# The routing's logits by VectorE in place of TensorE

**Trace summary.** How to read it: one execution, slowest core, us unless ns; L and a number is a source line. 1 busy time by engine, 2 the same in 40 slices (tenths; PEclk the granted TensorE clock), 3 DMA queues, 4 the chain that set the end, 5 groups by cost and what they waited for, 6 DMA issues and landing times.

```text
span 901.4 us, 38836 instructions
## 1 busy us (share of the span) xinstructions
PE 842.8 (93%) x14337; PEld 560.6 (62%) x14338; DVE 525.1 (58%) x1637; ACT 609.6 (68%) x643; POOL 293.7 (33%) x524
## 2 busy tenths in 40 slices
PE   5889999999999999999999999999999999929893
PEld 3556666666666666666666666666666666618793
DVE  6346666666666666666666666666666666342231
ACT  1667777777777777777777777777777777804452
POOL 3222233333223333333222333332233332223664
PEclk9899999999999999999999999999999999968997
DMA  7655666666556666655556666655666665847760
GB/s 175 147 135 142 140 148 145 141 150 136 138 132 141 146 147 137 148 132 138 134 135 145 147 142 145 149 134 137 132 143 147 145 140 132 204 150 212 201 184 27
DMA packets 145327, 130.78 MB, mean 145 GB/s; under 512 B 66754, under 2 KB 131341, under 8 KB 145164
## 3 DMA queue, kind: packets, MB, share of 16 engines
q1 hardware_dynamic: 138900, 121.53, 57.7%
q0 software_dynamic: 3136, 5.08, 2.1%
q10 hardware_dynamic: 3256, 3.74, 1.6%
HBM read 41.24 MB, written 8.68 MB: 55 GB/s over the span
## 4 chain that ended last, share of the span: by engine, by line
PE 63%; DVE 12%; issue 10%; SPq 5%; DMA 4%; POOL 4%; DVEq 1%; POOLq 0%; ACT 0%; ACTq 0%
PE ps L1205 20%; PE ps L1166 15%; PE ps L1096 10%; PE ps L1115 8%; DVE arena L689 3%; POOL out_x L414 2%; PE ps L1129 2%; PE ps L1122 1%; DVE arena L696 1%; PE ps L1107 1%; DVE arena L710 1%; POOL arena L411 1%; DVE y_s L770 1%; SPq L429 1%; PE ps L1147 1%
## 5 line engine op out<-in xcount | busy, mean ns | idle before, releaser
L558 ACT ACTIVATE arena<-ps 128x1200 f32<-128x1200 f32 x512 | 571.5, 1169 | 213.5 <-PE ps L1166 213.3
L1205 PE MATMUL ps<-arena 128*17 128x200 f32 x6144 | 311.7, 336 | 0.0
L1205 PEld LDWEIGHTS ps<-arena 128*17 128x17 f32 x6144 | 154.4, 97 | 143.6 <-issue 79.0
L1166 PE MATMUL ps<-arena 64*128 64x100 bf16 x6144 | 193.7, 205 | 7.1 <-DMA arena<-arena 5.2
L1166 PEld LDWEIGHTS ps<-arena 64*128 64x128 bf16 x6144 | 154.5, 94 | 54.6 <-issue 25.2
L309 POOL TENSOR_TENSOR arena<-arena 128x512 bf16<-128x512 f32 (+1 forms) x96 | 108.4, 1129 | 114.8 <-DVE arena L696 114.7
L1115 PE MATMUL ps<-wv_s,arena 128*128 128x128 f32 (+1 forms) x768 | 116.2, 291 | 0.0
L680 DVE CAST arena<-ps 128x512 bf16<-128x512 f32 (+1 forms) x96 | 63.3, 659 | 90.8 <-PE ps L1096 88.9
L1096 PE MATMUL ps<-arena,wk_s 128*128 128x512 f32 (+1 forms) x192 | 106.3, 637 | 7.0 <-DMA arena<-in_ctxT 7.0
L353 POOL DMA_INDIRECT y_dram<-row,slot_i x32 | 33.9, 1061 | 210.7 <-DVE slot_i L812 193.1
L710 DVE COPY arena<-ps 128x512 f32<-128x512 f32 (+1 forms) x96 | 62.1, 647 | 67.0 <-PE ps L1115 59.8
(11 more groups left out here) (116 smaller groups left out, 632.3 us busy)
## 6 DMA issues: line engine op xcount, KB each, us to landing
arena<-arena SPq DMA_DIRECT2D x192, 192.0 KB, 3.7
arena<-arena SPq DMA_DIRECT2D x192, 169.0 KB
arena<-in_ctxT SPq DMA_DIRECT2D x64, 256.0 KB, 3.8
arena<-arena SPq DMA_DIRECT2D x380, 25.0 KB, 1.9
arena<-in_ctxT SPq DMA_DIRECT2D x32, 210.0 KB, 2.4
arena<-in_pack SPq DMA_DIRECT2D x20, 259.0 KB, 2.8
arena<-y_dram SPq DMA_DIRECT2D x32, 128.5 KB, 2.9
arena<-in_pack ACTq DMA_DIRECT2D x12, 259.0 KB, 3.4
```

Of the source, the lines that this page charges most:

```text
L558: nc.scalar.activation(probs[u % PSLOTS], ps[:, r:r + UB, 0:4 * N], ACT.Exp, scale=SCALE)\
L1166: return nc.tensor.matmul(ps[:, bank, c * N:(c + 1) * N], ks[t // HT][rows, j, t % HT * P:(t % HT + 1) * P], qs[t // HT][rows, j, :], star ...
L1205: last = nc.tensor.matmul(ps[q:q + VW, O_BANK, c:c + 2 * N], va[:, t, p, :], probs[u % PSLOTS][:, k, i * 2 * N:(i + 1) * 2 * N], start=(t ...
```

**Starting point.**

| What | Before |
|---|---|
| median of 3 runs | 903.29 us |
| profiled execution | 903.2 us, span 901.4 us |
| TensorE matmul (PE) busy | 842.8 us, 93% |
| VectorE (DVE) busy | 525.1 us, 58% |
| ScalarE (ACT) busy | 609.6 us, 68% |
| from 400 to 600 us: PE, DVE busy; granted clock | 198.75 us, 129.60 us; 1.00 |
| R0's transpose, R1's product, mean of one | 305 ns, 243 ns |
| VectorE's copy of the transpose, mean of one | 262 ns |
| VectorE's sum of 64 elements to 8 | 207 ns |
| VectorE's wait for the third key chunk, from 500 to 526 us | 1.31 us |

**Computes.**

```python
x = x + xattn(layernorm(x), ctx)              # (32, 100, 128); 16 heads of 8
y = layernorm(x)
logits = y @ centroids.T                      # (3200, 128) x (128, 8)
assign = argmax(logits, axis=-1)
out = x + y + W2[assign] @ relu(W1[assign] @ layernorm(y) + b1[assign]) + b2[assign]
```

**Modification.** The centroids are repeated for all 100 rows when they are loaded (100 x 8 x 128 in place of 128 x 8). VectorE multiplies the rows with them in one instruction, at the place where it copied the transpose, and sums over the 128 features at the head of `choose`. R0 and R1 are gone from TensorE's jobs. The logits are in SBUF, no longer in the auxiliary bank. VectorE now waits for the centroids ahead of the loop, where TensorE did.

```diff
-JOBS = ["K0", "OT", "OX", "V2", "O", "K1", "V0", "R0", "K2", "V1", "R1", "Q", "R2"]
+JOBS = ["K0", "OT", "OX", "V2", "O", "K1", "V0", "K2", "V1", "Q", "R2"]
...
-        cent_s = sb("cent_s", [D, E])
+        cent_s = sb("cent_s", [N, E, D])
...
-            def take_yT(n):
-                dve.wait_ge(aux_ps, n + 1)
-                nc.vector.tensor_copy(yT[:, :], ps[:, AUX_BANK, 0:N]).then_inc(aux_free, 1)
-
-            def choose(b, link, n):
-
-                lg = ps[0:N, AUX_BANK, 0:E]
-                dve.wait_ge(aux_ps, n + 1)
-                link(nc.vector.tensor_reduce(lmax[:, :], lg, AX.X, ALU.max))
-                nc.vector.tensor_scalar(leq[:, :], lg, lmax[:, :], None, ALU.is_equal).then_inc(aux_free, 1)
-                dve.wait_ge(aux_free, n + 1)
+            def centroid_products(link):
+
+                link.count(nc.vector.tensor_tensor(y_cent[:, :, :], y_s[:, :].unsqueeze(1).to_broadcast([N, E, D]),
+                                                   cent_s[:, :, :], ALU.mult))
+
+            def choose(link):
+
+                link.meet()
+                link(nc.vector.tensor_reduce(logit[:, :], y_cent[:, :, :], AX.X, ALU.add))
+                link(nc.vector.tensor_reduce(lmax[:, :], logit[:, :], AX.X, ALU.max))
+                link(nc.vector.tensor_scalar(leq[:, :], logit[:, :], lmax[:, :], None, ALU.is_equal))
...
                 if previous:
-                    take_yT(job(b, "R0", kind))
+                    centroid_products(rlink)
...
-                    choose(b - 1, rlink, job(b, "R1", kind))
+                    choose(rlink)
...
-            def rowsT(b, n):
-                pe.wait_ge(aux_free, n)
-                pe.wait_ge(r_norm, b + 1)
-                nc.tensor.transpose(ps[:, AUX_BANK, 0:N], y_s[:, :], ident_s[0:N, 0:N]).then_inc(aux_ps, 1)
-
-            def logits(n):
-
-                pe.wait_ge(aux_free, n)
-                nc.tensor.matmul(ps[0:N, AUX_BANK, 0:E], yT[:, :], cent_s[:, :], start=True, stop=True).then_inc(aux_ps, 1)
...
-        "centT": lay(np.asarray(L0_ffn_centroids).T),
+        "cent": lay(np.broadcast_to(np.asarray(L0_ffn_centroids), (N, E, D))),
```

More of the change, by code:

```diff
@@ L73 @@
 O_BANK, AUX_BANK = 6, 7
-JOBS = ["K0", "OT", "OX", "V2", "O", "K1", "V0", "R0", "K2", "V1", "R1", "Q", "R2"]
-SLOT = {"K0": 0, "OT": 2, "OX": 3, "T": 3, "V2": 4, "O": 5, "K1": 6, "V0": 8, "R0": 9, "K2": 10, "V1": 12, "R1": 13,
-        "Q": 14, "R2": 15}
+JOBS = ["K0", "OT", "OX", "V2", "O", "K1", "V0", "K2", "V1", "Q", "R2"]
+SLOT = {"K0": 0, "OT": 2, "OX": 3, "T": 3, "V2": 4, "O": 5, "K1": 6, "V0": 8, "K2": 10, "V1": 12, "Q": 14, "R2": 15}
 EARLY_BANK = {"K0": 0, "K1": 1, "K2": 2, "V0": 3, "V1": 4}
@@ L90 @@
     "last": [n for n in JOBS if n[0] in "OR" or n == "V2"],
-    "after": ["OT", "OX", "O", "B0", "R0", "R1", "R2"],
-    "again": ["T", "Q", "O", "R0", "R1", "R2"],
+    "after": ["OT", "OX", "O", "B0", "R2"],
+    "again": ["T", "Q", "O", "R2"],
 }
@@ L122, with build @@
 ARENA = 22116
-def build(nc, x, ctxT, wqT, wkT, wvT, woT, bo, centT, pack, w2, b2, ident, rank, headmask, lower, ids, first_row,
+def build(nc, x, ctxT, wqT, wkT, wvT, woT, bo, cent, pack, w2, b2, ident, rank, headmask, lower, ids, first_row,
           prefix, tile_row, pad_row, out):
@@ L161, in build @@
         y_stats, y_mv, y_var, y_rstd = (sb(n, [N, w]) for n, w in (("y_stats", 6), ("y_mv", 2), ("y_var", 1), ("y_rstd", 1)))
-        x1_s, y_s, yT = sb("x1_s", [N, D]), sb("y_s", [N, D]), sb("yT", [D, N])
+        x1_s, y_s = sb("x1_s", [N, D]), sb("y_s", [N, D])
+        y_cent, logit = sb("y_cent", [N, E, D]), sb("logit", [N, E])
         lmax, lfirst, slot_f = (sb(n, [N, 1]) for n in ("lmax", "lfirst", "slot_f"))
@@ L231, in build @@
                   ("wq", wq_s[:, :], wqT), ("wv", wv_s[:, :], wvT), ("bo", bo_s[:, :], bo),
-                  ("wo", wo_s[:, :], woT), ("cent", cent_s[:, :], centT), ("lower", lower_s[:, :, :], lower),
+                  ("wo", wo_s[:, :], woT), ("cent", cent_s[:, :, :], cent), ("lower", lower_s[:, :, :], lower),
                   ("rank", rank_s[:, :], rank), ("run", run[:, :], first_row),
@@ L271, in build @@
         f_T_ps, f_T, f_h_ps, f_hid, f_y_ps, f_half, f_o_done = sems("f_T_ps f_T f_h_ps f_hid f_y_ps f_half f_o_done")
-        X_STEPS, R_STEPS, Q_STEPS, O_STEPS = 2, 8, 2, 3
+        X_STEPS, R_STEPS, Q_STEPS, O_STEPS = 2, 11, 2, 3
         block = stack.enter_context(nc.Block())
@@ L280, in __init__, with count @@
                 self.eng, self.s, self.i, self.per, self.n = eng, s, i, per, 0
-            def __call__(self, ins):
+            def count(self, ins):
                 self.n += 1
@@ L285, in __call__, with meet @@
                 ins.then_inc(self.s, 1)
+            def meet(self):
                 self.eng.wait_ge(self.s, self.i * self.per + self.n)
+            def __call__(self, ins):
+                self.count(ins)
+                self.meet()
         @block.gpsimd
@@ L921, in _ @@
             batch(0, 0, "first")
-            for name in ("x1", "rank", "run"):
+            for name in ("x1", "rank", "run", "cent"):
                 dve.wait_ge(loaded[name], 16)
@@ L938, in _ @@
             row_norm(B - 1, rlink)
-            take_yT(job(B, "R0", "after"))
+            centroid_products(rlink)
             y_variance()
-            choose(B - 1, rlink, job(B, "R1", "after"))
+            choose(rlink)
             y_norm(B - 1, 1)
@@ L1040, in _ @@
                         row_norm(again, rlink)
-                        take_yT(job(b, "R0", "again"))
+                        centroid_products(rlink)
                         y_variance()
-                        choose(again, rlink, job(b, "R1", "again"))
+                        choose(rlink)
                         y_norm(again, par)
@@ L1234, in beside @@
                             output(n)
[L1235 to L1238, removed]
                         else:
@@ L1271, in _ @@
             batch(0, "first")
-            for name in ("wo", "cent", "lower"):
+            for name in ("wo", "lower"):
                 pe.wait_ge(loaded[name], 16)
@@ L1283, in _ @@
             nc.tensor.transpose(ps[0:1, AUX_BANK, 0:N], ok_col[:, :], ident_s[0:N, 0:N]).then_inc(aux_ps, 1)
-            rowsT(B - 1, job(B, "R0", "after"))
-            logits(job(B, "R1", "after"))
             ranks(B - 1, job(B, "R2", "after"))
@@ L1335, in _ @@
                         nc.tensor.matmul(ps[0:N, AUX_BANK, 0:D], g_oT, wo_s[:, :], start=True, stop=True).then_inc(aux_ps, 1)
-                        rowsT(again, job(b, "R0", "again"))
-                        logits(job(b, "R1", "again"))
                         ranks(again, job(b, "R2", "again"))
```

**Forecast.** TensorE was taken to set the pace, at 24.0 us a batch. About 0.2 us more per batch, some 6 us over 29 batches, plus 1 to 2 us of drain, gave 910 us, between 899 and 916.

**Effect.** The edit cost 1.2% of the run time.

The change makes the kernel slower: 914.69 us, the median of 4 runs (914.38 to 915.19), against 903.24 us before (4 runs). The ratio is 1.0124, with a 95% interval of 1.0107 to 1.0141. The forecast was 910 us, between 899 and 916.

A forecast was written before the change was run, and what follows sets the result against it.

The forecast's parts named there:

- TensorE's two jobs were on the path: On TensorE, the removed transpose (0.30 us) and product (0.27 us) both lie on the chain of waits.
- the 17 us that the prediction gave if nothing followed: Over 32 batches, the gain from taking the transpose and product off TensorE, if nothing followed: about 17 us.
- The product is hidden: VectorE's added product, about 1.2 us, fits where VectorE waits 1.31 us for the third key chunk.
- The sum is late: VectorE's 1.2 us sum before the choice makes values to ranks about 4.1 us against TensorE's 3.35: some 0.75 us lost.
- The net per batch: Per batch TensorE loses some 0.75 us and saves 0.57: about 0.2 us more, some 6 us over 29 batches.
- The drain: Behind the last batch, where nothing overlaps the sum, the change adds 1 to 2 us.
- The strongest way to the other side: Sum overlaps neighbours or takes half its time: wait about 0.15 us, 0.4 us kept per batch, 891 us; faster: chance 0.15.

**Why the prediction was right.**

**The main cause.** The sum of 1,024 elements (1.22 us) stood on VectorE between the copy of the value chunk and the emptying of the query bank, and TensorE can't start the ranks before that. It waited there 0.87 us in each of 29 batches, 25.3 us in all, which is more than the removed transpose and product gave, some 0.65 us per batch. With the sum cut to 64 elements and all else kept, the kernel took 886.27 us; with the whole sum moved ahead of the value copy, in exchange with a normalization, 887.79 us; with the change as it is, 914.69 us.

**TensorE's two jobs were on the path: right.** The prediction took 0.30 us for the transpose and 0.27 us for the product, 0.57 us per batch. With the wait away, a middle batch took 23.27 us with the moved sum and 23.29 us with the short one, against 23.93 before: 0.64 to 0.66 us. The excess lies at the transpose: from the start of the weighted values ahead of it to that of the scores behind it TensorE took 498.86 - 497.32 = 1.54 us before, and 512.39 - 511.25 = 1.14 with the moved sum, 0.40 us less where 0.30 was counted. No run leaves out VectorE's product and sum as well, so what the two jobs are worth alone is read from these two kernels. The whole gain, 903.2 - 887.8 = 15.4 us with all work kept, comes near the 17 us that the prediction gave if nothing followed.

**The product is hidden: right.** It took 1.19 us and went into VectorE's gap before the third key chunk, which shrank from 1.31 us to 0.28. The kernel with the short sum still had it whole, and was 1.9% faster than before the change.

**The sum is late: right, and undersized.** The prediction put about 4.1 us from the end of the values to the ranks, where TensorE has work for 3.35: a loss of some 0.75 us. The trace has 4.26 us. The sum was estimated at 1.2 us and took 1.22; the choice and the first two query steps were put at 1.65 us and took 1.70. The prediction's terms add to 1.14 + 1.2 + 1.65 = 3.99, so that it left some 0.1 us for the hand-overs, and these took 0.20: 0.12 between the bias addition and the sum, 0.03 behind the sum, 0.05 from VectorE to TensorE. TensorE's 3.35 us were counted between modelled ends; to the recorded start of the ranks its work is 520.23 - 516.95 = 3.28 in the run with the moved sum, from 515.79 + 1.16 = 516.95 on. Between starts, TensorE took 516.45 - 511.02 = 5.43 us from the values to the ranks, and 520.23 - 515.79 = 4.44 with the sum moved. The sum's place costs 0.99 us per batch, not 0.75.

**The net per batch: right in direction, low in size.** Forecast 0.75 - 0.57, about 0.2 us more; measured 24.27 - 23.93 = 0.34, which is the loss of 0.99 less the 0.65 saved. The wait of 0.87 us shows less than the 0.99 because it counts from the modelled end of the matmul before.

**Drain and start.** The drain was put at 1 to 2 us; the way from the last output copy to the expert table grew from 11.3 to 12.6 us. The term that the prediction left out was the start: the repeated centroids are 400 KB in place of 4 KB, loaded ahead of the second batch's operands, and the first output copy came at 54.4 us in place of 51.6. TensorE's wait for a context chunk from 20 to 62 us grew with it, before and after:

```profile
PE ps L1096 <- DMA arena<-in_ctxT: 2.1, 1, 2.1
PE ps L1102 <- DMA arena<-in_ctxT: 5.1, 1, 5.1
```

With the short sum and with the moved one, where nothing changes ahead of the first output copy, that copy came at 53.5 and 53.6 us and the wait was 4.9 and 4.7. With the load moved behind the second batch's operands the copy came at 52.4 and the wait was 3.3. So 1 to 2 us are the load's, each start being that of one execution, and the rest of the 2.8 us is not settled. (That run as a whole took 922.56 us, since VectorE's wait for the centroids stood ahead of the next batch's keys.) The start and the low batch loss are why the time is 4.7 us above the forecast.

**Where the profiled 11.8 us lie.** Start 2.8; from the first to the last output copy 748.3 - 740.2 = 8.1; drain 1.3; the expert phase gives back 0.4. The sum is 11.8.

**The strongest way to the other side** was that the sum overlaps its neighbours or takes half its time. It didn't, at 1,220 ns. But the time forecast for that case, 891 us, is close to the 886 to 888 us that the kernel takes once the sum is out of the way.

The Trainium skill's page "VectorE: DVE Perf Modes", in "The TRN2 errata", gives (N + 151) / 0.96 ns for an fp32 `tensor_tensor` addition; an estimate by that page is 1,224 ns at 1,024 elements. The product, a `tensor_tensor` multiplication, measured 1,194 ns: the trace agrees within 3%. The sum along the features, another instruction, took 1,220 ns.

**What to carry to other kernels.**

When two engines hand one buffer to and fro, work moved to the idle one is free only in the gaps before its hand-overs; add up the stretch from the last thing that it receives to the next thing that it must give back, hand-overs included, and compare that with what the other engine has to do meanwhile. Here the same product and sum gave 1.2% more time or 1.8% less, by where the sum stood in the order. And a larger constant needs both its load and the wait for it in the right place: with VectorE's wait for it at the head of the loop, a later load cost TensorE one wait of 7.2 us.

**What the runs showed of the hardware.**

GpSimd's addition of one column, 189 ns before, took 1,146 ns when it met VectorE's product. GpSimd's timeline after:

```profile
507.92 1.14 POOL L345 TENSOR_TENSOR y_var<-y_mv,eps_s 100x1 f32<-100x1 f32 x1 [0.54 <-DVE y_mv L783]
509.14 0.55 POOL L347 TENSOR_TENSOR y_rstd<-y_var,half_s 100x1 f32<-100x1 f32 x1
```

It ends at 509.06, just behind the product (507.82 + 1.19 = 509.01). The Trainium skill's page "SBUF — State Buffer", in "Who interferes with whom", says that a VectorE instruction with two SBUF inputs contends with a GpSimd instruction that reads SBUF; this trace agrees. It cost no time, since the kernel with the short sum has it too (1,110 ns).

In the slot ahead of the value copy the sum was not stretched. The last normalization took a mean of 925 ns there in the kernel before, beside GpSimd's subtraction, and 341 ns when it was moved away. The sum in its place, with the same subtraction running from 515.78 to 516.80 beside it, took 1.21 us, as long as elsewhere (a mean of 1.22):

```profile
515.78 1.02 POOL L315 TENSOR_TENSOR arena<-arena 128x420 bf16<-128x420 f32 x1 [0.55 <-DVE arena L702]
```

The Trainium skill's page "SBUF — State Buffer", in "Who interferes with whom", says that this kind of sum (`tensor_reduce`) never contends with GpSimd on trn2, and the trace agrees. The exchange of the two instructions thus also took 0.58 us per batch off VectorE.
